# Layer 0 projections: tokens loaded first in two halves and normalised first, query weights centred inside the loop of steps

**Trace summary.** The page is one execution under the profiler, slowest core; times in us unless marked ns, Lnnn a source line. Parts: engine busy times, 40 slices in busy tenths (PEclk is TensorE's granted clock), DMA queues, the critical chain, the costliest instruction groups (busy, mean ns, idle before and its releaser), DMA issues. The chain is left out here.

```text
span 2205.9 us, 43116 instructions
## 1 busy us (share of the span) xinstructions
PE 1994.0 (90%) x13031; PEld 1709.7 (78%) x13031; DVE 1500.8 (68%) x4243; ACT 1153.0 (52%) x2626; POOL 678.8 (31%) x1298
## 2 busy tenths in 40 slices
PE   5798796989999986799999885999879999988998
PEld 3544485779999983699999774999769999976887
DVE  6788576858878883788888772322268888875565
ACT  3656443756766752566666411444246666653333
POOL 3422102013333310333334155544323333312221
PEclk9899898999999996899999897999989999988999
DMA  2157302012212104520000024999810000014441
GB/s 67 33 109 196 129 1 72 2 56 71 78 52 78 56 17 155 183 88 0 0 0 0 29 95 159 315 318 315 282 41 23 14 21 14 15 32 122 117 116 39
DMA packets 145257, 193.66 MB, mean 88 GB/s; under 512 B 45084, under 2 KB 113284, under 8 KB 142216
## 3 DMA queue, kind: packets, MB, share of 16 engines
q1 hardware_dynamic: 119912, 152.40, 23.1%
q10 hardware_dynamic: 17584, 18.82, 2.6%
q0 software_dynamic: 7632, 20.85, 2.5%
HBM read 169.86 MB, written 56.62 MB: 103 GB/s over the span
## 5 line engine op out<-in xcount | busy, mean ns | idle before, releaser
L2631 DVE COPY l2f_x_t<-bank 128x256 f32<-128x256 f32 x111 | 47.1, 424 | 178.5 <-PE bank L2354 178.5
L2496 POOL DMA_INDIRECT l2f_y_rows<-l2f_y,l2f_target x111 | 111.6, 1005 | 115.9 <-ACT l2f_y L2464 113.7
L705 ACT ACTIVATE l1a_prob<-l1a_masked,l1a_shift,l1a_q_scale 128x512 f32<-128x512 f32 x128 | 104.5, 816 | 76.2 <-DVE l1a_shift L763 74.1
L705 ACT ACTIVATE l2a_prob<-l2a_masked,l2a_shift 128x512 f32<-128x512 f32 x128 | 92.8, 725 | 78.5 <-DVE l2a_shift L767 75.8
L705 ACT ACTIVATE l3a_prob<-l3a_masked,l3a_shift 128x512 f32<-128x512 f32 x128 | 92.7, 725 | 78.4 <-DVE l3a_shift L767 75.7
L2366 PE MATMUL bank<-l2f_x_t,l2f_w 128*128 128x128 f32 x888 | 118.4, 277 | 0.2 <-DVE l2f_x_t L2631 0.2
L1315 ACT ACTIVATE l0a_prob_t<-bank 128x512 f32<-128x512 f32 x128 | 76.2, 599 | 64.5 <-PE bank L1253 63.7
L2366 PEld LDWEIGHTS bank<-l2f_x_t,l2f_w 128*128 128x128 f32 x888 | 109.0, 193 | 0.6 <-issue 0.5
L1332 DVE TENSOR_REDUCE l0a_coarse<-bank 128x32 f32<-128x512 f32 x128 | 87.5, 688 | 26.1 <-PE bank L1243 24.4
L757 DVE CUSTOM_DVE_ANT_0 l3a_masked<-bank,l3a_side 128x512 f32<-128x512 f32 x128 | 88.4, 691 | 14.1 <-issue 12.8
L757 DVE CUSTOM_DVE_ANT_0 l2a_masked<-bank,l2a_side 128x512 f32<-128x512 f32 x128 | 88.4, 691 | 11.7 <-issue 10.4
(11 more groups left out here) (605 smaller groups left out, 7455.1 us busy)
## 6 DMA issues: line engine op xcount, KB each, us to landing
l2f_w<-w_rows SPq DMA_DIRECT2D x111, 304.0 KB
l1a_side<-rms SPq DMA_DIRECT2D x16, 1024.0 KB, 4.8
l2f_x_rows_of<-x_slots ACTq DMA_DIRECT2D x111, 128.0 KB, 3.9
w_rows<-in_l2f_w SPq DMA_DIRECT2D x4, 2048.0 KB
l2f_hots<-l2f_y_rows SPq DMA_DIRECT2D x8, 768.0 KB, 9.9
l3f_raw<-in_l3f_w SPq DMA_DIRECT2D x24, 256.0 KB, 3.8
l3f_mix<-shares SPq DMA_DIRECT2D x16, 384.0 KB, 3.8
l2f_w_rest<-in_l2f_w SPq DMA_DIRECT2D x111, 48.0 KB
```

Of the source, the lines that this page charges most:

```text
L705: act.activation(prob[:, unit, :], masked[:, unit, :], ACT.Exp, bias=shift[:, unit:unit + 1], scale=q_scale[:, slot, t:t + 1] if qk_norm e ...
L2496: pool.indirect_dma_start(y_rows, bass.IndirectOffsetOnAxis(target[:, b:b + 1], 0), y[:, b % of.Y_SLOTS, :], None).then_inc(y_stored[b % o ...
L2631: dve.tensor_copy(x_t[:, b % 2, :], turn_bank[b % 2][:, 0:D]).then_inc(x_kept, 1)
```

**Starting point.**

| what | value |
|---|---|
| median time of 3 runs | 2209.59 us |
| time of the profiled execution | 2207.66 us |
| its span | 2205.9 us |
| PE, DVE, ACT, POOL busy over the span | 90%, 68%, 52%, 31% |
| VectorE's first instruction (centring begins) | 12.97 us |
| VectorE's first bias of the loop of steps | 29.97 us |
| 0 to 30 us: PE, DVE, ACT, POOL busy | 10.04, 13.26, 3.87, 6.06 us |
| 30 to 54 us: PE, DVE, ACT, POOL busy | 19.29, 20.95, 14.58, 12.31 us |
| 54 to 70 us: PE, DVE, ACT, POOL busy | 15.06, 13.32, 14.71, 11.42 us |

**Reference program.**

```python
x = x + _L0_xattn_ref(_layernorm(x, axis=-1), ctx_1024, Wq, bq, Wk, bk, Wv, bv, Wkv_dca, bkv_dca, ...)
...
# inside, per head of HD = 16: queries from x, keys and values from ctx
q = _ln(q, qn_w, qn_b)          # (t - mean) * rsqrt(var + 1e-6) * w + b over the 16 columns of a head
...
k = _ln(kv[..., :HD], kn_w, kn_b)
v = kv[..., HD:]
```

**Change tried.** The tokens are loaded in two halves, on the two issuing queues, ahead of everything else; the identity goes ahead of the context. VectorE takes the moments and normalises first, then centres the key and value weights (two marks of their own), then their biases. The centring of the query weights and bias moves to the end of VectorE's part of step 4 of the loop. TensorE turns the normalised tokens before it projects steps 0 and 1. The normalised tokens have 8 slots in place of 4. The block of GpSimd is as before.

```diff
-        self.slots = TT if keep else 4
+        self.slots = TT if keep else slots
...
-        norm = Norm(st, m, turn_bank[0:2], whole=True)
+        norm = Norm(st, m, turn_bank[0:2], whole=True, slots=TT)
...
             def _(sp):
-                sp.dma_start(wkv[:], dram["wkv"]).then_inc(kv_loaded, 16)
...
+                sp.dma_start(m.x[:, rest, :], dram["x"].rearrange("(t p) d -> p t d", p=P)[:, rest, :]).then_inc(x_rest_loaded, 16)
+                sp.dma_start(wkv[:], dram["wkv"]).then_inc(weight_loaded, 16)
...
             def _(act):
-                act.dma_start(m.x[:], dram["x"].rearrange("(t p) d -> p t d", p=P)).then_inc(x_loaded, 16)
+                act.dma_start(m.x[:, 0:TT // 2, :], dram["x"].rearrange("(t p) d -> p t d", p=P)[:, 0:TT // 2, :]).then_inc(x_loaded, 16)
+                act.dma_start(m.ident[:], dram["ident"]).then_inc(ident_loaded, 16)
                 act.dma_start(ctx_t[:], dram["ctx_t"]).then_inc(ctx_loaded, 16)
-                act.dma_start(m.ident[:], dram["ident"]).then_inc(x_loaded, 16)
...
                     if s == key_steps:
-                        pe.wait_ge(centred_done, 2)
+                        pe.wait_ge(centred_done, 3)
...
+                pe.wait_ge(ident_loaded, 16)
+                norm.tensor(pe)
+                norm.ready(pe)
                 pe.wait_ge(ctx_loaded, 16)
                 pe.wait_ge(centred_done, 1)
                 project(0)
-                project(1)
-                pe.wait_ge(x_loaded, 32)
-                norm.tensor(pe)
-                norm.ready(pe)
                 for s in range(steps + 3):
-                    if 1 <= s and s + 1 < steps:
+                    if s + 1 < steps:
                         project(s + 1)
...
-                dve.wait_ge(kv_loaded, 16 * kv_loads)
-                for w in (wkv[:], wkv_last[:], bkv[:, 0, :], bkv[:, 1, :]):
-                    centre(w.rearrange("p (h a d) -> p h a d", h=HEADS, a=2)[:, :, 0, :])
-                dve.memset(sums[:], 0.0).then_inc(centred_done, 1)
-                dve.wait_ge(centred_done, 1)
-                dve.wait_ge(x_loaded, 32)
-                norm.vector(dve)
+                dve.wait_ge(x_loaded, 16)
+                norm.take_moments(dve, 0)
+                dve.wait_ge(x_rest_loaded, 16)
+                norm.take_moments(dve, 1)
+                norm.normalise(dve)
+                dve.wait_ge(weight_loaded, 32)
+                for n, w in enumerate((wkv, wkv_last)):
+                    centre(w[:].rearrange("p (h a d) -> p h a d", h=HEADS, a=2)[:, :, 0, :])
+                    dve.memset(marks[:, n:n + 1], 0.0).then_inc(centred_done, 1)
+                dve.wait_ge(centred_done, 2)
+                dve.wait_ge(bias_loaded, 48)
+                for n in range(2):
+                    centre(bkv[:, n, :].rearrange("p (h a d) -> p h a d", h=HEADS, a=2)[:, :, 0, :])
...
-                dve.wait_ge(q_loaded, 16 * q_loads)
-                centre(wq[:].rearrange("p c (h d) -> p (c h) d", d=H0))
-                centre(bq[:].rearrange("p (h d) -> p h d", d=H0))
...
+                def centre_queries():
+                    dve.wait_ge(q_loaded, 32)
+                    centre(wq[:].rearrange("p c (h d) -> p (c h) d", d=H0))
+                    centre(bq[:].rearrange("p (h d) -> p h d", d=H0))
+                    dve.memset(marks[:, 2:3], 0.0).then_inc(centred_done, 1)
...
                     if s >= 4:
                         keep(s - 4)
+                    if s == 4:
+                        centre_queries()
```

More of the change, by code:

```diff
@@ L120, with __init__ @@
     SETS = 2
-    def __init__(self, st, m, banks, whole=False, parts=False, keep=False):
+    def __init__(self, st, m, banks, whole=False, parts=False, keep=False, slots=4):
         self.m, self.banks, self.whole, self.parts, self.keep = m, banks, whole, parts, keep
@@ L142, in tile, with take_moments, normalise @@
         return self.banks[t % 2][:, 0:D].rearrange("p (c q) -> p c q", c=DC)
+    def take_moments(self, dve, n):
+        m, of = self.m, self.set_of(n)
+        for t in of:
+            last = dve.bn_stats(self.stats[:, t, :], m.x[:, t, :])
+        last.then_inc(self.stats_done, 1)
+        dve.wait_ge(self.stats_done, n + 1)
+        for t in of:
+            last = dve.bn_aggr(self.moments[:, t, :], self.stats[:, t, :])
+        last.then_inc(self.moments_done, 1)
+        dve.wait_ge(self.moments_done, n + 1)
+        at = slice(of[0], of[-1] + 1)
+        dve.tensor_scalar(self.spread[:, at], self.moments[:, at, 1], self.EPS, None, ALU.add).then_inc(self.spread_done, 1)
     def vector(self, dve, between=None, after=None):
-        m = self.m
         for n in range(self.SETS):
[L147 to L157, removed]
+            self.take_moments(dve, n)
         if between:
             between()
+        self.normalise(dve, after)
+    def normalise(self, dve, after=None, tiles=range(TT)):
+        m = self.m
         def keep_low(t):
@@ L166, in keep_low @@
                               ALU.subtract).then_inc(self.low_done, 1)
-        for t in range(TT):
+        for t in tiles:
             dve.wait_ge(self.rstd_done, t * self.SETS // TT + 1)
@@ L183, in gpsimd, with invert, tensor @@
         for n in range(self.SETS):
[L184 to L188, removed]
+            self.invert(pool, n)
+    def invert(self, pool, n):
+        at = slice(self.set_of(n)[0], self.set_of(n)[-1] + 1)
+        pool.wait_ge(self.spread_done, n + 1)
+        pool.tensor_tensor(self.rstd[:, at], self.spread[:, at], self.m.minus_half[:, at], ALU.pow).then_inc(self.rstd_done, 1)
+    def tensor(self, pe, use=None, tiles=range(TT)):
         def use_tile(t):
@@ L203, in tensor, with scalar @@
         use_tile(TT - 1)
-    def scalar(self, act, after=None):
+    def scalar(self, act, after=None, tiles=range(TT)):
         m = self.m
-        for t in range(TT):
+        for t in tiles:
             act.wait_ge(self.turned, t + 1)
@@ L890, in small_project_stage @@
     rows = 2 * HEADS
-    common, kv_loads, q_loads, gain_loads = P - LAST_KEYS, 5, 2, 12
+    rest = slice(TT // 2, TT)
+    common, gain_loads = P - LAST_KEYS, 12
     with Stage(nc, m, "l0p") as st:
@@ L898, in small_project_stage @@
         sums = st.sbuf("sums", [P, 2 * HEADS])
+        marks = st.sbuf("marks", [P, 3])
         gain = st.sbuf("gain", [P, 5, H0])
@@ L916, in small_project_stage @@
         turn_bank = st.banks("turn", 4)
-        norm = Norm(st, m, turn_bank[0:2], whole=True)
-        (x_loaded, set_up, kv_loaded, q_loaded, loaded, ctx_loaded, own, centred_done, cleared, shares_set, projected, head_done, v_done, squares_done,
+        norm = Norm(st, m, turn_bank[0:2], whole=True, slots=TT)
+        (x_loaded, x_rest_loaded, ident_loaded, set_up, weight_loaded, bias_loaded, q_loaded, loaded, ctx_loaded, own, centred_done, cleared, shares_set, projected, head_done, v_done, squares_done,
          variance_done, root_done, rstd_done, scaled, gained, normed, high_done, low_done, turned, kept, shared_kept, kinds_set) = st.sems(
-            "x_loaded", "set_up", "kv_loaded", "q_loaded", "loaded", "ctx_loaded", "own", "centred_done", "cleared", "shares_set", "projected", "head_done",
+            "x_loaded", "x_rest_loaded", "ident_loaded", "set_up", "weight_loaded", "bias_loaded", "q_loaded", "loaded", "ctx_loaded", "own", "centred_done", "cleared", "shares_set", "projected", "head_done",
             "v_done", "squares_done", "variance_done", "root_done", "rstd_done", "scaled", "gained", "normed",
@@ L945, in _ @@
             def _(sp):
-                sp.dma_start(wkv[:], dram["wkv"]).then_inc(kv_loaded, 16)
[L947 to L950, removed]
+                sp.dma_start(m.x[:, rest, :], dram["x"].rearrange("(t p) d -> p t d", p=P)[:, rest, :]).then_inc(x_rest_loaded, 16)
+                sp.dma_start(wkv[:], dram["wkv"]).then_inc(weight_loaded, 16)
+                sp.dma_start(wkv_last[:], dram["wkv_last"]).then_inc(weight_loaded, 16)
+                sp.dma_start(bkv[:, 0, :], dram["bkv"].partition_broadcast(P)).then_inc(bias_loaded, 16)
+                sp.dma_start(bkv[0:common, 1, :], dram["bkv"].partition_broadcast(common)).then_inc(bias_loaded, 16)
+                sp.dma_start(bkv[common:P, 1, :], dram["bkv_last"].partition_broadcast(LAST_KEYS)).then_inc(bias_loaded, 16)
                 sp.dma_start(wq[:], dram["wq"].rearrange("(c p) n -> p c n", p=P)).then_inc(q_loaded, 16)
@@ L1048, in project @@
                             if i == KT - 1:
+                                pe.wait_ge(centred_done, 2)
                                 pe.wait_ge(shares_set, 2)
@@ L1099, in centre @@
                     link(dve.scalar_tensor_tensor(w, per_row(sums[:, 0:n]), -1.0 / H0, w, ALU.mult, ALU.add))
-                dve.wait_ge(kv_loaded, 16 * kv_loads)
-                for w in (wkv[:], wkv_last[:], bkv[:, 0, :], bkv[:, 1, :]):
-                    centre(w.rearrange("p (h a d) -> p h a d", h=HEADS, a=2)[:, :, 0, :])
```

(7 more changed lines are left out.)

**After the run.** About level: a run takes 0.31% less time than it did.

Over 20 runs each, the median went from 2213.77 us (2206.14 to 2227.65) to 2208.83 us (2204.97 to 2216.72). The ratio is 0.9969, with a 95% interval of 0.9955 to 0.9983; of 2213.77 us that is 6.9 us less (3.8 to 10.0). The two medians lie 4.9 us apart, which is inside that interval. The three runs before the forecast had a median of 2209.59 us; the larger set lies 4.2 us higher.

The account below looks back on a forecast made before the run. Loads, then VectorE, were taken to bound the kernel at the start, with no overlap between stages. Winning 9 us less 1 gave 8 us: 2209.6 - 8 = 2201.6 us, range 2196.5 to 2206.5 us.

Parts of the forecast that it names:

- What was won ahead of the loop: Stretch before the projection loop: its first VectorE bias was to come at 20 to 22 us instead of 29.97, winning 8 to 10 us.
- GpSimd's order: Norm ahead of the loop: GpSimd copies the context, landing at 10 to 12 us, before the first power ends at 12 to 14.
- TensorE turns and projects meanwhile and should be ready just before.: Ahead of the loop: TensorE was to finish just before the loop begins at 20 to 22 us; no wait was charged.
- the way to the other side: Start and loop: cold TensorE runs more at the lower clock, steps wait, kernel ends near 2215 us; chance of slower 0.05.
- What was given back in the loop: End of step 4: the moved query centring, 2.35 us, partly free in VectorE's 2.48 us idle time, was charged 1 us.
- The sum: Whole kernel: 9 us won less 1 us given back, or 8 us, taken from 2209.6 us to give 2201.6 us.

**Why the time came out as it did.**

The kernel became faster by 0.31% (0.17 to 0.45), and the main cause is that the tokens and their norm go first: they are loaded first, VectorE normalises before it centres the key and value weights, and TensorE turns the tokens before it projects. With the query centring put back ahead of the loop, so that the reordering was left alone, the ratio was 0.9971 (0.9956 to 0.9986) and the attention stage of layer 0 began at 82.84 us; before it had begun at 89.21 us in one profile and 88.46 us in another, with the full change at 83.51 us. With the centring moved alone, the ratio was 0.9998 (0.9978 to 1.0018). The pieces of the reordering (loads, order on VectorE, order on TensorE, eight slots for the normalised tokens) were not tried one by one, so their shares stay open.

**What was won ahead of the loop: forecast 8 to 10 us, measured 7.74.** The loop is the 12 steps of projections; VectorE's first bias in it went from 29.97 to 22.23 us. The trace splits it: the moments of the norm, 3.86 us that stood between the centring and the scaling (16.78 to 20.64 us), now run while the other loads land; the query centring, 2.35 us, left this stretch; VectorE waits for TensorE for 1.87 us in place of 2.77 + 0.23 = 3.00 us, 1.13 less; and what holds the chain starts at 12.60 us in place of 12.97, 0.37 us earlier. Together 7.71 us. In the kernel before, the longest wait for TensorE and the bias of step 1:

```profile
24.78 0.73 DVE L171 TENSOR_SCALAR l0p_norm_xn<-x,l0p_norm_moments,l0p_norm_rstd 128x256 f32<-128x256 f32 x2 [2.77 <-PE bank L199]
...
32.07 0.74 DVE L1135 TENSOR_TENSOR l0p_head<-bank,l0p_bkv 128x256 f32<-128x256 f32 x2
```

**GpSimd's order was read rightly.** The forecast had the context at 10 to 12 us and the powers of the norm, which GpSimd takes and VectorE's scaling needs, behind GpSimd's copies of the context. It landed at 10.7 us, and the scaling began at 12.60 us, although the second set of moments was done by 10.1 us. With the powers put ahead of the copies the loop began 2.76 us earlier.

**The step that failed: "TensorE turns and projects meanwhile and should be ready just before."** The forecast put the wait for TensorE at nothing; it was 1.87 us ahead of the loop and 1.14 us before step 1. VectorE was ready for the loop at about 20.4 us, inside the 20 to 22 us of the forecast, and then stood 1.87 us for TensorE. Without that wait the stretch ahead of the loop would have won 9.6 us. It stood 1.14 us more before step 1, which is no longer projected ahead of the loop. At the start TensorE passed its 128x512 projections 0.86 us apart (20.21, 21.07 us), later 0.43 us apart (25.82, 26.25 us). In the kernel before, the 0.86 us spacing stood also between 32 and 36 us, where the granted clock was 0.50, the 1.2 GHz level; ahead of 28 us the granted clock is written as 1.00 in the traces, so at the start the spacing tells the rate and that column does not. TensorE had been idle until 13.16 us and then turned the tokens, busy for 4.34 us of the 4.72 us that this took. With four more matmuls from 7.63 us on, the projections ran fast from the first one, and the loop began at 20.63 us with no wait; the attention stage began 2.76 us earlier. That is what the slow start costs in the stage, from one execution. The forecast had named a cold TensorE only as the way to the other side, and priced it at nothing in its sum. The stretch of the kernel before with the granted clock of 0.50 (from and to, length, busy times, granted clock, DMA share, GB/s):

```profile
32.00:36.00 4.00, 4.00 (x6) 1.45 (x5) 3.97 (x11) 1.90 (x4) 0.34 (x1) 0.50 0.00 0
```

The Trainium skill, "TensorE: Matmul & The Clock Gate", Part 1, says that the engine's default is the throttled 1.2 GHz and that activity releases it. The factor of two between 0.86 and 0.43 us, and the run with added matmuls, agree.

**What was given back in the loop: forecast 1 us, measured 2.0.** From the loop's first bias to step 5 the kernel before took 19.12 us, the changed kernel 21.12. From step 0 to step 1 it took 3.36 us in place of 2.10 us; these 1.26 us, with the wait of 1.14 us in them, the forecast did not have. The centring itself cost 0.72 us (step 4 to step 5: 6.93 in place of 6.21 us): it lasted 3.28 us and filled the 2.48 us for which VectorE had waited there. So the price set on the centring was about right and the share of TensorE was missing. Since VectorE now waits ahead of the loop anyway, the centring would have been better left there: that kernel reached the attention stage 0.67 us sooner in its trace, though the whole times of the two kernels cannot be told apart.

**The sum and the level.** Forecast were 8 us less; the stage gave 5.70 us (4.95 us against a second profile), and the time 6.9 us by the ratio, whose interval of 3.8 to 10.0 us holds all of these. The forecast time of 2201.6 us lies 7.2 us below the measured 2208.83 us, which is also above the range's end of 2206.5 us. Of these 7.2 us, 3.1 us come from the smaller gain, since the medians lie 4.9 us apart and not 8 us. The larger part, 4.2 us, comes from the base: the time was reckoned down from 2209.59 us, the median of three runs, while 20 runs of the same kernel had a median of 2213.77 us and spread over 21 us. Whether the three runs were low by chance stays open. In the unchanged kernel, the grouped mixture of layer 2 alone took 325.8 us in one profile and 348.2 us in another.

**What to carry to other kernels.**

Work that needs only an early load belongs in the wait for the later ones; what is worth moving is read from which engine ends that wait afterwards, and here it became TensorE, so the second half of the change (2.35 us taken off VectorE ahead of the loop) bought nothing on top of the first. Before pricing a step that an idle TensorE must do, take the spacing of its matmuls at the start of the trace, not from the middle: here 0.86 in place of 0.43 us. A few microseconds in a kernel whose runs spread over 21 us are judged by the ratio of many runs and by the stage in the trace; an absolute forecast from three runs carries their luck.

**What the runs showed of the hardware.**

The same VectorE instruction took longer beside GpSimd. The centring's second pass over the query weights took 0.69 us and over the bias 0.43 us ahead of the loop, with GpSimd idle; inside the loop they took 1.04 and 0.92 us, while GpSimd's multiply and add of 128x512 went on, one of which rose from 1.27 to 1.59 us at the same time. The bias pass, begun at 42.31 us, ended 0.28 us after the GpSimd add that ended at 42.95 us. The two passes took 0.84 us longer than ahead of the loop, nearly all of the 0.90 us by which the centring took longer there (3.28 in place of 2.38 us). GpSimd's side shows it too: in the kernel with the centring put back ahead of the loop, the same add, begun at 41.39 us, took 1.26 us.

The Trainium skill, "SBUF — State Buffer", section "SBUF: two separate sides", says that a VectorE operation with two SBUF inputs and a GpSimd operation that reads SBUF share a port pair under an exclusive lock, the later one waiting. These passes read two tiles, and the longer times on both engines agree with it. No run here took GpSimd's work away inside the loop; only VectorE's passes were taken away.
